# Splitting the wide products of a folded-cluster and windowed-attention kernel into two column tiles of 64

**Profiler page.** The page is one execution under the profiler, slowest core; times in us unless marked ns, Lnnn a source line. Parts: engine busy times, 40 slices in busy tenths (PEclk is TensorE's granted clock), DMA queues, the critical chain, the costliest instruction groups (busy, mean ns, idle before and its releaser), DMA issues.

```text
span 963.6 us, 28648 instructions; the slowest of 8 cores (956.9 to 963.6 us)
## 1 busy us (share of the span) xinstructions
PE 898.6 (93%) x10813; PEld 610.7 (63%) x10813; DVE 646.4 (67%) x2229; ACT 602.8 (63%) x1987; POOL 333.2 (35%) x244
## 2 busy tenths in 40 slices
PE   1989889999999999999999999999999999999987
PEld 1666656666665756676665656676766666666654
DVE  5565388656866688655776778856776766666653
ACT  4272386657667577566577768575676756666663
POOL 4140033367422022366732012354842103333332
PEclk9999899999999999999999999999999999999998
DMA  8113212130241322211213142302023040321211
GB/s 183 35 37 79 48 34 56 41 78 15 49 81 45 69 62 65 56 36 49 56 39 79 42 91 61 65 2 55 23 41 75 16 95 26 69 72 46 64 45 29
DMA packets 58863, 53.16 MB, mean 55 GB/s; under 512 B 10196, under 2 KB 55960, under 8 KB 58728
## 3 DMA queue, kind: packets, MB, share of 16 engines
q1 hardware_dynamic: 57380, 50.64, 23.1%
q10 hardware_dynamic: 1348, 0.71, 0.4%
HBM read 31.11 MB, written 20.28 MB: 53 GB/s over the span
## 4 chain that ended last, share of the span: by engine, by line
PE 73%; DVE 10%; ACT 6%; issue 6%; POOL 3%; DMA 1%; SPq 0%; POOLq 0%; ACTq 0%; DVEq 0%
PE bank L1354 13%; PE bank L1235 10%; PE bank L1340 10%; PE bank L1164 9%; PE bank L1187 8%; PE bank L1317 7%; PE bank L1172 7%; PE bank L1293 3%; ACT sq L686 2%; ACT prob L651 2%; DVE msc L830 2%; DVE prob L1093 2%; POOL prob L615 1%; PE bank L1262 1%; DVE psums L1000 1%
## 5 line engine op out<-in xcount | busy, mean ns | idle before, releaser
L651 ACT ACTIVATE prob<-msc,nmx 128x196 f32<-128x196 f32 x588 | 263.2, 450 | 21.3 <-DVE nmx L830 11.9
L615 POOL TENSOR_TENSOR prob<-prob,rden 128x784 f32<-128x784 f32 x85 | 126.9, 1493 | 372.8 <-DVE rden L1088 372.8
L660 ACT ACTIVATE probT<-bank 112x512 f32<-112x512 f32 x211 | 125.1, 593 | 192.8 <-PE bank L1354 192.5
L830 DVE CUSTOM_DVE_ANT_0 msc<-bank,bmask 128x196 f32<-128x196 f32 x588 | 177.0, 356 | 63.7 <-PE bank L1340 61.0
L1354 PE MATMUL bank<-id_s,prob 128*112 128x128 f32 x1176 | 182.2, 280 | 17.4 <-POOL prob L615 9.9
L1354 PEld LDWEIGHTS bank<-id_s,prob 128*112 128x112 f32 x1176 | 126.6, 133 | 74.2 <-issue 43.7
L583 POOL TENSOR_TENSOR nrm<-nrm,nhalf 112x16 f32<-112x16 f32 x46 | 134.3, 2932 | 61.3 <-DVE nrm L1017 61.3
L1164 PE MATMUL bank<-xband,qk_s 96*128 96x448 f32 x336 | 139.6, 541 | 0.3 <-DVE kpad L913 0.3
L1340 PE MATMUL bank<-kpad,qwin 32*64 32x196 f32 x2352 | 132.9, 337 | 1.1 <-DVE kpad L906 0.8
L1235 PE MATMUL bank<-wq,xtok 97*112 97x288 f32 x448 | 121.1, 409 | 3.5 <-ACT qwin L705 1.6
L651 ACT ACTIVATION_READ_ACCUMULATOR prob<-msc,nmx 128x1 f32 x588 | 112.6, 191 | 0.0
(11 more groups left out here) (141 smaller groups left out, 1076.7 us busy)
## 6 DMA issues: line engine op xcount, KB each, us to landing
vring<-value_map SPq DMA_DIRECT2D x256, 73.5 KB
value_map<-vst SPq DMA_DIRECT2D x56, 168.0 KB
out<-xbuf SPq DMA_DIRECT2D x56, 168.0 KB, 2.0
xbuf<-in_x SPq DMA_DIRECT2D x12, 672.0 KB, 6.0
xbuf<-in_x SPq DMA_DIRECT2D x4, 336.0 KB, 7.5
mask_scratch<-in_table SPq DMA_DIRECT2D x48, 1.5 KB
wq<-in_w1t ACTq DMA_DIRECT2D x2, 192.0 KB
mask_scratch<-bmask SPq DMA_DIRECT2D x1, 294.0 KB
```

What stands on the lines that cost most here:

```text
L615: nc.gpsimd.tensor_tensor(four, four, rden[:, k % 2, :, None].broadcast_to([128, 4, NK]), ALU.mult)\
L651: last = nc.scalar.activation(prob[:, n % PROBS, j, 0:NK], msc[:, n % SCORED, j, :], ACT.Exp, bias=nmx[:, n % SCORED, j:j + 1], scale=-1.0 ...
L660: nc.scalar.activation(probT[:, d % 2, 0:m], turned_bank(img, d)[0:KA, 0:m], ACT.Copy).then_inc(s_trs[d % 2].sem, 1)
L830: last = nc.vector.tensor_tensor_reduce(out=msc[:, n % SCORED, j, :], in0=psS[j][:, NK * (n % 2):NK * (n % 2) + NK], in1=bmask[:, pair, :] ...
```

**Timings so far.**

- time, median of 3 runs: 962.91 us (962.05 to 963.64)
- span of the profiled execution (its slowest core): 963.6 us
- spans of the eight cores: 956.9 to 963.6 us
- mean granted TensorE clock, by core: 0.983 to 0.995
- TensorE weight loads: 610.7 us, 63%
- VectorE: 646.4 us, 67%
- ScalarE: 602.8 us, 63%
- GpSimd: 333.2 us, 35%
- qk product, 128 weight columns x 448 moving (L1164): 336 matmul records, 139.6 us busy, 541 ns each
- proj product, 128 x 448 (L1187): 220 records, 93.2 us busy, 547 ns each
- out0 products, 128 or 96 x 448 or 336 (L1293): 128 records, 51.4 us busy
- scores, tiles of 32 x 64, 196 moving (L1340): 2352 records, 132.9 us busy, 337 ns each

**Computes.**

```python
def _L0_conv_ref(x, W1, b1, Wv, bv, W2, b2, alpha, beta):
    val = conv1x1(x, Wv, bv)
    xq = conv1x1(x, W1, b1)
    ...
    sim = jax.nn.sigmoid(beta + alpha * jnp.einsum('bmc,bnc->bmn', cn, xn))
    idx = jnp.argmax(sim, axis=1)
    mask = jax.nn.one_hot(idx, PH * PW, axis=1, dtype=sim.dtype)
    sim = sim * mask
    agg = jnp.einsum('bmn,bnc->bmc', sim, vf) + center_values
    agg = agg / (mask.sum(axis=-1, keepdims=True) + 1.0)
    out = jnp.einsum('bmn,bmc->bnc', sim, agg)
    ...
    out = conv1x1(out, W2, b2)
    return out

def _L1_conv_ref(x, qkv_w, qkv_b, proj_w, proj_b, bias_table):
    ...
    qkv = jnp.einsum('bcyx,oc->boyx', x, qkv_w) + qkv_b[None, :, None, None]
    ...
    attn = jnp.stack([jnp.einsum('bhdyx,bhdyx->bhyx', q, kp[:, :, :, i // win:i // win + H, i % win:i % win + W]) for i in range(win * win)], axis=2)
    attn = attn + bias_table.T[None, :, :, None, None]
    attn = jax.nn.softmax(attn, axis=2)
    out = jnp.zeros((B, heads, dh, H, W), x.dtype)
    for i in range(win * win):
        dy, dx = (i // win, i % win)
        out = out + attn[:, :, i][:, :, None] * vp[:, :, :, dy:dy + H, dx:dx + W]
    out = out.reshape(B, C, H, W)
    out = jnp.einsum('bcyx,oc->boyx', out, proj_w) + proj_b[None, :, None, None]
    return out

x = x + _L0_conv_ref(_gn(x), ...)
x = x + _L1_conv_ref(_gn(x), ...)
```

**Patch.** A new helper `product` issues a product as two: weight columns 0 to 63 to output partitions 0 to 63, and the rest (64 or 32 columns) to the partitions from 64 on, with the same moving operand. It takes the place of the single product in `qk`, `proj` and `out0`. Of `proj` and `out0` only the 96 output channels that are used are computed now, where some had 128 weight columns before. The order of the jobs and all waits stay.

```diff
+            def product(out, weights, moving, start, stop, skip=False):
+                m = weights.shape[-1]
+                for lo in (0, 64):
+                    last = mm(out[lo:min(lo + 64, m)], weights[:, lo:min(lo + 64, m)], moving, start=start, stop=stop,
+                              skip_group_check=skip)
+                return last
+
...
                     for t in range(2):
-                        last = mm(ps[:, 0:BAND], qk_s[:, t, 128 * k:128 * k + 128], xband[0:HC, (NBAND * img + b) % 2, t, :],
-                                  start=(t == 0), stop=(t == 1))
+                        last = product(ps[:, 0:BAND], qk_s[:, t, 128 * k:128 * k + 128],
+                                       xband[0:HC, (NBAND * img + b) % 2, t, :], t == 0, t == 1)
...
                         for u, tile in ((0, ps), (1, psX[INDEX[other] % 3])):
-                            mm(tile[:, 0:BAND], pt_s[:, 0, HC * u:HC * u + 128], ochan[:, 0, :], start=True, stop=False,
-                               skip_group_check=True)
+                            product(tile[:, 0:BAND], pt_s[:, 0, HC * u:HC * u + HC], ochan[:, 0, :], True, False, True)
                     pe.wait_ge(s_on.sem, s_on.at(img, 3 * (b + 1)))
                     for e in range(1 if final else 0, 2):
-                        last = mm(ps[:, 0:BAND], pt_s[:, e, HC * t:HC * t + 128], ochan[:, e, :], start=(e == 0), stop=(e == 1),
-                                  skip_group_check=final)
+                        last = product(ps[:, 0:BAND], pt_s[:, e, HC * t:HC * t + HC], ochan[:, e, :], e == 0, e == 1, final)
...
                     m = (4 if hf == 0 else 3) * TOK
-                    w = 128 if t == 0 else HC
-                    last = mm(ps[0:w, 0:m], gout[:, 2 * v + fc, HC * t:HC * t + w], simT[:, 4 * TOK * hf:4 * TOK * hf + m],
-                              start=True, stop=True)
+                    last = product(ps[0:HC, 0:m], gout[:, 2 * v + fc, HC * t:HC * t + HC],
+                                   simT[:, 4 * TOK * hf:4 * TOK * hf + m], True, True)
```

**Effect.** Change in run time: +19.1%.

The changed kernel took 1147.38 us (median of 5) against 963.0 us beside it: a ratio of 1.191 (95% interval 1.189 to 1.193), or 184 us more. One of the five took 1169.0 us, with a granted clock of 0.97 on the cores of one die, and the ratio leaves it out. The result is far outside the range that was forecast (964 to 1012 us), in the direction that was forecast.

The account below looks back on a forecast made before the run. TensorE, busy for 93% of the span, was taken to bound the kernel. Borders of 150 blocks at 0.21 us add 32 us there, three quarters of which, 24 us, lengthen the kernel to 986 us (range 964 to 1012).

Parts of the forecast that it names:

- they should overlap fully: In qk, proj and out0, two halves side by side need the same 0.378 us per record as one unsplit product.
- halves that run one after another: In the split products, each job would grow by up to 1.5 us, time past 1100 us; no separate chance given.
- The borders: On TensorE, switching between full array and tiles costs a split job about 0.25 us between full-width work, 0.16 ahead of scores.
- 0.09 + 0.16 = 0.25 us: Per split job between full-width work: 0.09 us read ahead of scores, 0.16 at a tiled block's end with its stagger.
- 150 blocks at 0.21 us: Across qk, proj and out0 jobs, neighbours sharing borders: an estimated 32 us added on TensorE.
- The direction of the forecast, slower: Whole kernel: the split makes it slower, 986 us expected, chance 0.83.
- No shortening by the split: In the split products, each half still streams all 448 columns, so the 0.378 us per record does not shrink.
- Three quarters of TensorE's added work reaches the end: By TensorE's 73% share of the chain, 24 of its 32 added us reach the kernel's time.

**Why the prediction was wrong.**

The forecast was 986 us, in a range of 964 to 1012; the changed kernel took 1147.4 us, where the kernel before takes 963.

**The cause.** The output projection of layer 1 (proj) and the products called out0 have 96 weight columns, and the change cut them into 64 and 32. In these runs a tile of 64 columns and one of 32 never worked at the same time: the array finished one width, then took up the other. So both halves stream their 448 (or 336) columns one after another, and a proj job takes 3.53 us in place of 1.5 to 1.6. Padded to 64 + 64 it took 1.65 us, cut into 32 + 32 + 32 it took 1.63. Cutting the 96 columns into thirds, and nothing else, brought the kernel from 1147.4 to 987.3 us. That is 160 of the 184 us. The busy times say the same: TensorE was busy for 1084.4 us with 64 + 32 and for 924.5 with the thirds, 160 us less; 56 proj jobs x 1.90 us are 106 of them, and out0's busy time fell by the other 54, from 103.3 to 48.9. It isn't the number of rows in use, 128 in proj and out0 and 96 in qk (queries and keys): proj padded to 64 + 64 kept its 128 rows, and a qk job, which takes 1.65 us as 64 + 64, took 3.54 when it was cut into 64 + 32 + 32, and the kernel then took 1133.4 us (one run) against 980.1, with only qk split in both.

**The step that failed: "they should overlap fully".** The forecast had the two halves of every product run side by side and so cost nothing but their borders. I took that overlap from the kernel's products for the attention scores (scores), where 16 records took 0.83 us, and from its weighted sums of values (attend), where 32 took 0.59. Both rows were read rightly, and both show tiles of one width only. They bear on qk (64 + 64), whose halves did overlap, starting 7 ns apart; they say nothing of 64 beside 32, and that overlap, put at full, measured nothing. The same rows held a hint: scores use tiles of 64 columns, attend tiles of 32, and attend began only when the streams of scores were over, which I priced as a border. Inside a proj or out0 job every product changes the width, and what that costs is less its own 94 ns than the 0.75 us (2 records x 375 ns) of streaming that nothing shares any more.

**The rival that came true, in part.** I had named halves that run one after another, over 1100 us, and set it aside because of scores. It held for 120 of the 204 jobs, those with 64 + 32 (56 of proj and 64 of out0). Comparing each call's widths with the rows that were to vouch for it would have separated the three users.

**The borders: right for a job, and in sum by luck.** A border is where the work changes between the whole array and its tiles. I put a split job between work on the whole array at 0.09 + 0.16 = 0.25 us, and the sum at 24 us. A qk job costs 94 ns more ahead of it and 148 ns more up to the next work, 0.24 us in all. The 0.16 I had put down to the end of a tiled block with the stagger of its tiles; of the 148 ns, 94 stand at the end, and 52 are the lateness of the second record, at the block's start. With qk alone split the kernel took 17 us more, and with all three products split into tiles of equal width 24.2 us more (987.3 against 963.2). So 986 us was the time of a kernel without unequal halves, but two errors cancelled in the 24: I had 150 blocks at 0.21 us, 32 us on TensorE, of which three quarters would count, and with the thirds TensorE was busy for 25.9 us more (155 blocks, 0.17 us each), of which the kernel lost 24.2. The direction of the forecast, slower, came from these borders, which are 24 of the 184 us; it is no sign that the mechanism was right.

**No shortening by the split: right.** A product on half of the weight columns still streams all 448 moving columns; the unsplit job takes 375 ns a record, and so does each half.

**Three quarters of TensorE's added work reaches the end: too low.** With qk alone split, TensorE was busy for 19.3 us more and the kernel 17 us slower, or 88%; for the whole change it was 184 of 186 us. The share of the chain that TensorE held (73%) is a poor price for work added to the engine that is already busy for 93%: as the work grew, its share of the chain rose to 84%, and the waits of the others grew beside it: GpSimd waited 372.8 us for VectorE in its largest wait before, and 484.0 after.

The Trainium skill bears on this in "TensorEngine Tiling (Array Packing)". Under "Tiling Modes" it lists 128 rows by 64 columns (2 tiles) and 128 by 32 (4 tiles) as configurations of their own, and under "Key Properties" it says: "Changing tiling mode (not just tile) drains the TensorE". The runs agree: 94 ns at each change of width with no load hidden across it, and no overlap of a product with one of the other width. By that rule the halves of 64 and 32 had to run one after another. Eight records one after another, where two halves side by side need the time of four, are 4 x 0.375 = 1.5 us more a proj job, most of the 1.90 us that 64 + 32 cost it over the thirds.

**What to carry to other kernels.**

In these runs products on column tiles ran beside each other only where their tiles had one width; cut 96 columns into 3 x 32, or pad to 64 + 64, and don't cut them into 64 + 32. Even then a cut of a product that fills the array buys nothing and costs up to 0.24 us for each block that stands between full-width work: 94 ns at either end, and a second weight load that isn't hidden (52 ns for 64 columns). When a row is to vouch for an overlap, see that it shows the same shapes, for each call that the change touches. Layouts that mix in other ways (other rows together with other columns) were not tried here.

**What the runs showed of the hardware.**

- Between tiled and whole array (qk's 64 + 64 among transposes), and between tiles of 64 and of 32 columns (proj's 64 + 32), 93 to 94 ns pass beyond the end of the 375 ns stream, in either direction. The second record behind the change is 52 ns late with 64 weight columns and 25 ns late with 32.
- Two products of 64 columns, or three of 32, on tiles of one width start 6 to 7 ns apart and pass in the time of one: with 96 columns cut into thirds, 12 records in 1.63 us, where 12 x 0.375 = 4.5 us would be needed one after another. The Trainium skill, "TensorE: Matmul & The Clock Gate", Part 3 ("Measured speedup vs the span model"), gives a measured factor of 2.38 for three column tiles with 512 moving columns; here, with 448, it is 4.5 / 1.63 = 2.8, borders included.
- The number of rows in use, 96 (qk) or 128 (proj padded to 64 + 64), changed neither the overlap nor the 375 ns: both jobs took 1.65 us.
